# Keeping a residual sum in PSUM through its normalisation, fewer zero products, and a reordered front in a Mamba and mixture-of-experts block

### Which function is being tuned?

```python
def _L0_attn_ref(x, ...):                     # the caller passes layernorm(x)
    residual = x
    xn = x * rsqrt(mean(square(x)) + RMS_EPS) * norm_scale
    u, z = split(xn @ in_proj_w + in_proj_b, 2)
    u = silu(causal_depthwise_conv1d(u, conv_kernel, conv_bias))     # 4 taps
    dt = (u @ dt_in_w + dt_in_b) @ dt_out_w + dt_out_b + dt_bias
    dt = clip(softplus(dt), 0.001, 0.1)
    b, c = tanh(u @ b_proj_w + b_proj_b), tanh(u @ c_proj_w + c_proj_b)
    y = selective_scan(u, dt, b, c, -exp(a_log), d)    # h = exp(dt*a)*h + dt*u*b; y = sum(h*c) + u*d
    y = y * silu(z)
    return residual + y @ out_proj_w + out_proj_b

x = x + layernorm(_L0_attn_ref(layernorm(x), ...))     # x: (4, 1024, 128), inner 256, 16 states
x = x + layernorm(_L0_ffn_ref(layernorm(x), Wg, W1, W2))   # 8 experts, top 2, relu, 128 -> 256 -> 128
```

### Which lines change?

The projection, which lies in PSUM, is overwritten there with the sum of projection and x0b (the scaled x with the output bias); `bn_stats` and the scaling that makes xc read that place, where they read a copy `r` in SBUF. The zero products asked for around the residual sum of j = 0 go from 14 to 7, those of j = 1 stay at 8; both pieces stand in the same step, so 22 become 15. In the front, the conv bias product of BEFORE's half 1 opens its accumulation ahead of the four shifted products and takes the place of two zero products; half 1's tanh and silu go before half 0's; `u_conv` lies in PSUM and ScalarE makes it from the product itself, with the bias of u joined to that of the convolution; the turn of OWN's x goes behind rcb on TensorE, `onehot` behind the tanh on ScalarE, and the scaling that gives x0b moves from VectorE to GpSimd. The silu of OWN's half 1 goes from step 1 to step 2.

```diff
     TRANSPOSED_B = (3, 5, 7, 9, 11, 13, 15)
+    U_ORDER = (tuple(range(H))[::-1], tuple(range(H)))
     OPEN = 3
...
     BANK_TOKENS = T // H
-    KEEP = (14, 8)
+    KEEP = (7, 8)
...
         u_plain = hs[:, 0:T + HALO]
-        u_conv = hc[:, 0:T]
         wplain = hc[:, T:T + P]
...
         CB = [GA[:, T:2 * T], ps("CB", T)[:, :]]
+        u_conv = CB[1]
         EO = [GB, GA[:, 0:T], CB[0], CB[1]]
...
             sem(n) for n in ("e_exp", "e_square", "dt_soft", "dt_half", "dt_ready", "later_ready", "dtu_first", "dtu_ready"))
-        shift_ready = sem("shift_ready")
+        shift_ready, bias_joined = sem("shift_ready"), sem("bias_joined")
         dtu_second, hc_first, y_bank = sem("dtu_second"), sem("hc_first"), sem("y_bank")
...
                              ALU.mult, ALU.mult).then_inc(wz_ready, 1)
+            pool.wait_ge(x_centered, 1)
+            pool.wait_ge(rstd_done["x"], 2)
+            for t in range(TT):
+                last = gp.tensor_scalar(tile(x0b, t), tile(xt[OWN], t), rs["x"][OWN][:, t:t + 1], 1.0, ALU.mult, ALU.mult)
+            last.then_inc(x0_ready, 1)
+            pool.wait_ge(x0_ready, 1)
+            pool.wait_ge(out_centered, 1)
+            pool.wait_ge(dt_ready, 1)
+            gp.tensor_tensor(tiles(x0b[:, :]), tiles(x0b[:, :]),
+                             rest("bout").unsqueeze(1).to_broadcast([P, TT, d_model]), ALU.add).then_inc(x0b_ready, 1)
+
...
-            pool.wait_ge(x0_ready, 1)
-            pool.wait_ge(out_centered, 1)
-            gp.tensor_tensor(tiles(x0b[:, :]), tiles(x0b[:, :]),
-                             rest("bout").unsqueeze(1).to_broadcast([P, TT, d_model]), ALU.add).then_inc(x0b_ready, 1)
             for s in range(states):
...
-            OWN_PIECES = [(0, lambda: u_half(OWN, 0)), (1, lambda: u_half(OWN, 1)), (4, lambda: projections(OWN)),
+            OWN_PIECES = [(0, lambda: u_half(OWN, 0)), (2, lambda: u_half(OWN, 1)), (4, lambda: projections(OWN)),
                           (6, high_c),
...
             act.wait_ge(first_loaded, 16)
+            ac.activation(first("bias_conv", 0, 1), first("bias_u", 0, 1), ACT.Identity, scale=first("tap", HALO, 1),
+                          bias=first("bias_conv", 0, 1)).then_inc(bias_joined, 1)
             ac.activation(wplain[:, :], first("win", 0, P), ACT.Copy, scale=first("nscale")).then_inc(wplain_ready, 1)
...
             ac.activation(u_plain[:, 0:T], half(GA, 0), ACT.Identity, bias=first("bias_u", 0, 1)).then_inc(u_plain_taken, 1)
-            act.wait_ge(u_plain_taken, 1)
-            ac.activation(u_conv, u_plain[:, 0:T], ACT.Identity, scale=first("tap", HALO, 1),
+            act.wait_ge(bias_joined, 1)
+            ac.activation(u_conv, half(GA, 0), ACT.Identity, scale=first("tap", HALO, 1),
                           bias=first("bias_conv", 0, 1)).then_inc(tap_done, 1)
...
             ac.activation(rest("w_rcb"), rest("w_rcb"), ACT.Copy, scale=0.5).then_inc(w_ready, 1)
+            act.wait_ge(a_exp, 1)
+            ac.activation(rest("a_log"), rest("a_log"), ACT.Copy, scale=-1.0).then_inc(a_ready, 1)
+            for h in U_ORDER[BEFORE]:
+                u_half(BEFORE, h)
             ac.activation(onehot[:, :].rearrange("p (s m) -> p s m", s=states),
                           rest("pick").unsqueeze(2).to_broadcast([P, states, P]), ACT.Copy).then_inc(onehot_ready, 1)
-            act.wait_ge(a_exp, 1)
-            ac.activation(rest("a_log"), rest("a_log"), ACT.Copy, scale=-1.0).then_inc(a_ready, 1)
-            for h in range(H):
-                u_half(BEFORE, h)
-            take_xnT(OWN)
             projections(BEFORE)
...
                 soft_dt(h)
+            take_xnT(OWN)
             act.wait_ge(b_first, 1)
...
+            def add_bias_u(c, h, **flags):
+                pe.wait_ge(cbias_ready, 1)
+                return mm(half(GU[c], h), cbias[0:taps + 1, h * P:(h + 1) * P],
+                          trow[0:taps + 1, 2 * inner + c * T:2 * inner + (c + 1) * T], **flags)
+
...
                 pe.wait_ge(wu_ready, 1)
-                pe.wait_ge(cbias_ready, 1)
                 pe.wait_ge(xnT_taken, c + 1)
...
                     at = k if c else HALO - k
-                    mm(half(GU[c], h), wu[:, k * inner + h * P:k * inner + (h + 1) * P], xnT[c][:, at:at + T],
-                       start=k == 0, stop=False)
-                mm(half(GU[c], h), cbias[0:taps + 1, h * P:(h + 1) * P],
-                   trow[0:taps + 1, 2 * inner + c * T:2 * inner + (c + 1) * T], start=False, stop=True).then_inc(u_done, 1)
+                    last = mm(half(GU[c], h), wu[:, k * inner + h * P:k * inner + (h + 1) * P], xnT[c][:, at:at + T],
+                       start=c == OWN and k == 0, stop=c == BEFORE and k == HALO)
+                if c == OWN:
+                    last = add_bias_u(c, h, start=False, stop=True)
+                last.then_inc(u_done, 1)
...
                     pe.wait_ge(rank_taken, c)
-                for h in range(H):
-                    pe.wait_ge(u2_ready, H * c + h + 1)
-                    last = mm(GB[:, :], rest("w_rcb", h * P, P), half(u2[c], h), start=h == 0, stop=h == H - 1)
+                for k, h in enumerate(U_ORDER[c]):
+                    pe.wait_ge(u2_ready, H * c + k + 1)
+                    last = mm(GB[:, :], rest("w_rcb", h * P, P), half(u2[c], h), start=k == 0, stop=k == H - 1)
                 last.then_inc(rcb_done, 1)
...
             transpose_x(BEFORE)
-            keep_clock(2, half(Y, 1))
+            add_bias_u(BEFORE, 1, start=True, stop=False)
             project_u_plain()
...
             keep_clock(2, half(Y, 1))
+            keep_clock(2, half(Y, 1))
+            project_rcb(BEFORE)
             transpose_x(OWN)
             keep_clock(2, half(Y, 1))
-            project_rcb(BEFORE)
-            keep_clock(5, half(Y, 1))
             project_dt(BEFORE)
...
             def silu_u(c, h):
-                dve.wait_ge(u_tanh, H * c + h + 1)
+                dve.wait_ge(u_tanh, H * c + U_ORDER[c].index(h) + 1)
                 ve.scalar_tensor_tensor(half(u2[c], h), half(th, h), 1.0, u_before_tanh(c, h),
...
             convolve()
+            for h in U_ORDER[BEFORE]:
+                silu_u(BEFORE, h)
             normalize_x(OWN)
-            for h in range(H):
-                silu_u(BEFORE, h)
-            dve.wait_ge(rest_loaded, 16)
-            ve.tensor_tensor(rest("bias_dt"), rest("bias_dt"), rest("bias_dt2"), ALU.add).then_inc(bias_ready, 1)
-            dve.wait_ge(bias_ready, 1)
-            ve.tensor_scalar(lo_dt[:, :], rest("bias_dt"), -1.0, ln_lo, ALU.mult, ALU.add)
-            ve.tensor_scalar(hi_dt[:, :], rest("bias_dt"), -1.0, ln_hi, ALU.mult, ALU.add).then_inc(bias_ready, 1)
-            normalize("x", OWN, TT, lambda t: tile(x0b, t), lambda t: tile(xt[OWN], t)).then_inc(x0_ready, 1)
             def center_out():
...
+            dve.wait_ge(rest_loaded, 16)
+            ve.tensor_tensor(rest("bias_dt"), rest("bias_dt"), rest("bias_dt2"), ALU.add).then_inc(bias_ready, 1)
             dve.wait_ge(rcb_done, 1)
...
                              ALU.mult).then_inc(rank_taken, 1)
+            dve.wait_ge(bias_ready, 1)
+            ve.tensor_scalar(lo_dt[:, :], rest("bias_dt"), -1.0, ln_lo, ALU.mult, ALU.add)
+            ve.tensor_scalar(hi_dt[:, :], rest("bias_dt"), -1.0, ln_hi, ALU.mult, ALU.add).then_inc(bias_ready, 1)
             center_out()
...
-            OWN_PIECES = [(0, lambda: silu_u(OWN, 0)), (1, lambda: silu_u(OWN, 1)), (6, lambda: clip_dt(0)),
+            OWN_PIECES = [(0, lambda: silu_u(OWN, 0)), (2, lambda: silu_u(OWN, 1)), (6, lambda: clip_dt(0)),
                           (6, lambda: clip_dt(1)), (9, lambda: exp_times(0)), (9, lambda: exp_times(1)),
...
                         dve.wait_ge(proj_done, tiles_to(j) + t + 1)
-                        ve.tensor_tensor(tile(r[j], t), projected(t), tile(part(x0b, j), t), ALU.add).then_inc(r_ready, 1)
+                        ve.tensor_tensor(projected(t), projected(t), tile(part(x0b, j), t), ALU.add).then_inc(r_ready, 1)
                     if t:
                         dve.wait_ge(r_ready, tiles_to(j) + t)
-                        last = ve.bn_stats(st["r"][j][:, 6 * (t - 1):6 * t], tile(r[j], t - 1))
+                        last = ve.bn_stats(st["r"][j][:, 6 * (t - 1):6 * t], projected(t - 1))
                 last.then_inc(bn["r"], 1)
...
                 dve.wait_ge(rstd_done["r"], j + 1)
-                scale_and_add("r", j, xc[j], r[j], part(xt[OWN], j), xc_ready)
+                for t in range(ST[j]):
+                    ve.scalar_tensor_tensor(tile(xc[j], t), projected(t), rs["r"][j][:, t:t + 1], tile(part(xt[OWN], j), t),
+                                            ALU.mult, ALU.add).then_inc(xc_ready, 1)
```

### Where does the old version spend its time?

How to read it: one execution, slowest core, us unless ns; L and a number is a source line. 1 busy time by engine, 2 the same in 40 slices (tenths; PEclk the granted TensorE clock), 3 DMA queues, 4 the chain that set the end, 5 groups by cost and what they waited for, 6 DMA issues and landing times.

```text
span 148.7 us, 2881 instructions; the slowest of 8 cores (147.0 to 148.7 us)
## 1 busy us (share of the span) xinstructions
PE 116.5 (78%) x600; PEld 77.3 (52%) x602; DVE 128.2 (86%) x303; ACT 96.3 (65%) x226; POOL 88.8 (60%) x87
## 2 busy tenths in 40 slices
PE   5989999997920084439978688878999999999960
PEld 1333443432400021319977577857468778879950
DVE  4498979899999999999799989897999989487872
ACT  3039488749999967898677996539058773432450
POOL 6308313399999996990999998998723000020043
PEclk9999999998885555555699999999999999999999
DMA  3730007999981699999600015542000000000002
GB/s 78 169 136 0 2 12 129 289 289 297 322 301 41 167 259 291 280 151 185 253 0 4 2 21 46 78 68 77 0 2 4 0 0 0 7 0 0 0 0 71
DMA packets 7259, 14.99 MB, mean 101 GB/s; under 512 B 534, under 2 KB 5270, under 8 KB 6220
## 3 DMA queue, kind: packets, MB, share of 16 engines
q1 hardware_dynamic: 7244, 14.83, 39.3%
HBM read 14.47 MB, written 0.36 MB: 100 GB/s over the span
## 4 chain that ended last, share of the span: by engine, by line
PE 47%; DVE 15%; ACT 15%; issue 13%; POOL 6%; ACTq 1%; POOLq 1%; DVEq 1%
PE HT L1050 7%; DVE hs L1312 6%; PE G L1062 6%; PE HT L879 5%; PE Y L846 5%; PE Y L856 4%; PE G L963 4%; ACT Y L750 3%; PE HT L856 3%; POOL db L598 3%; PE G L879 2%; DVE db L1292 2%; DVE dtu L1257 2%; PE HT L881 1%; PE G L904 1%
## 5 line engine op out<-in xcount | busy, mean ns | idle before, releaser
L564 POOL TENSOR_TENSOR db<-dtu,b_bc 128x1024 f32<-128x1024 f32 x9 | 21.1, 2353 | 2.2 <-DMA b_bc<-b_rows 2.2
L846 PE MATMUL Y<-fw,hc 128*128 128x128 f32 x128 | 20.2, 288 | 1.5 <-POOL hc L578 1.1
L846 PEld LDWEIGHTS Y<-fw,hc 128*128 128x128 f32 x128 | 16.0, 150 | 4.8 <-issue 3.7
L598 POOL TENSOR_TENSOR db<-dtu,b_bc 128x768 f32<-128x768 f32 x9 | 16.6, 1859 | 1.3 <-DVE dtu L1257 1.3
L1050 PE MATMUL HT<-xn1T,w_sb 128*128 128x384 f32 (+1 forms) x64 | 16.5, 383 | 0.3 <-ACT xn1T L773 0.3
L736 ACT ACTIVATE early<-dt,rw 128x128 f32<-128x128 f32 (+1 forms) x40 | 16.0, 466 | 0.0
L1312 DVE TENSOR_TENSOR_SCAN hs<-HT,db 128x770 f32<-128x770 f32 x8 | 14.0, 1751 | 0.3 <-issue 0.3
L802 ACT ACTIVATE hT<-HT 128x384 f32<-128x384 f32 x16 | 7.9, 492 | 9.8 <-PE HT L1050 9.8
L1312 DVE TENSOR_TENSOR_SCAN hs<-early,G 128x770 f32<-128x770 f32 x7 | 12.2, 1750 | 2.2 <-PE G L963 1.7
L1062 PE MATMUL G<-w_sb,hT 128*128 128x128 f32 x96 | 12.8, 278 | 0.0
L503 POOL TENSOR_TENSOR rs_r<-rs_r,neg_half 128x3 f32<-128x3 f32 (+1 forms) x2 | 1.4, 710 | 18.8 <-DVE rs_r L1106 18.8
(11 more groups left out here) (225 smaller groups left out, 293.2 us busy)
## 6 DMA issues: line engine op xcount, KB each, us to landing
b_bc<-b_rows SPq DMA_DIRECT2D x6, 1024.0 KB, 12.3
w_sb<-w SPq DMA_DIRECT2D x2, 1024.0 KB, 19.7
b_bc<-b_rows SPq DMA_DIRECT2D x2, 512.0 KB, 8.2
b_bc<-b_rows SPq DMA_DIRECT2D x3, 256.0 KB, 6.4
trow<-c_rows SPq DMA_DIRECT2D x4, 192.0 KB, 10.2
rw<-rest_w SPq DMA_DIRECT2D x1, 513.5 KB, 6.5
dtu<-c_rows SPq DMA_DIRECT2D x1, 512.0 KB, 11.1
u_own<-c_rows SPq DMA_DIRECT2D x1, 512.0 KB, 16.2
```

The lines of the kernel that those rows point to most:

```text
L564: last = gp.tensor_tensor(halves(big(db, s)), halves(dtu[BEFORE][:, :]), b_bc[:, s * T:(s + 1) * T].unsqueeze(1).to_broadcast([P, H, T]), ...
L598: gp.tensor_tensor(halves(flat_db(n))[:, :, 1:], of_sub(dtu[OWN], j), part(b_bc[:, s * T:(s + 1) * T], j).unsqueeze(1).to_broadcast([P, H, ...
L846: return mm(dst, src, first("ident"), start=start, stop=stop, is_transpose=True)
```

### How fast was the old version?

| | before |
|---|---|
| time, median of 3 runs | 150.26 us (149.97 to 150.3) |
| profiled execution, its own time | 150.54 us |
| span of the slowest core in it | 148.7 us |
| spans of the 8 cores | 147.0 to 148.7 us |
| granted TensorE clock, mean of each core | 0.886 to 0.902 |
| busy in the span | TensorE 116.5, VectorE 128.2, ScalarE 96.3, GpSimd 88.8 us |
| chain that ended last | TensorE 47%, VectorE 15%, ScalarE 15%, issue 13%, GpSimd 6% |

### Did it help?

Run time went down by 0.65%.

| | before | after |
|---|---|---|
| time, median | 150.31 us (6 runs: five from 149.97 to 150.32, one of 160.71) | 149.22 us (148.77 to 149.63, 6 runs) |
| ratio of the runs | | 0.9935, 95% interval 0.9918 to 0.9952 |
| span of the slowest core, profiled | 148.7 us | 147.6 us |

The change made the kernel faster by 0.65%, about 1.0 us, where 2.7 us were forecast.

The account below looks back on a forecast made before the run. The front was taken as one chain to rcb and dt, with VectorE and GpSimd filled behind it, the later stage as bound by TensorE: 150.3 - 1.3 (front) - 1.4 (later stage) = 147.6 us, range 146.5 to 149.2.

Parts of the forecast that it names:

- the front's term: Front, x to rcb and dt: reordering brings rcb 1.3 us earlier, counted in full at the end.
- its lead of 1.4 us: Later stage: seven fewer zero products and quicker xc start TensorE's transposes near 106.8 instead of 108.29.
- TensorE is nearly full: Behind the zero products: TensorE is busy for 20.42 of 20.70 us, so the 1.4 us reach the end.
- The term of 1.4 us: Later stage, residual sum: 15 zero products and xc from PSUM gain 1.4 us at the end.
- The front's rcb: End of the front: one half's product behind the last silu, rcb's end near 17.5 instead of 18.8.
- A shift of the front passes through: Behind the front: VectorE nearly filled (12.63 of 13.00 us), GpSimd filled, so 1.3 us counts in full.
- named as a risk: Front: GpSimd's x0b scaling slows VectorE's normalisation; with xc still 0.73 us each and late transposes, 150.8 us; slower 0.07.

### Why was the prediction wrong?

The forecast was 147.6 us, a gain of 2.7: 1.3 from the front and 1.4 from the residual sum with its zero products, both carried in full to the end. Measured were 149.22 us, a gain of 1.0 with an interval of 0.7 to 1.2; the forecast's range ended at 149.2. The direction was right, rcb did come sooner, and TensorE and xc did get their lead in the later stage. What failed is the size of the front's term and, in both parts, how much reaches the end.

**Main cause: in the later stage TensorE's lead did not reach the end, because GpSimd's products held VectorE up and TensorE then waited for VectorE.** The forecast said that TensorE, busy for 20.42 of 20.70 us behind the zero products, would carry its lead of 1.4 us to the end (its own times, 108.29 and 106.8, give 1.5). TensorE did get the lead: the first expert product came 1.85 us after the first xc instead of 3.37, a gain of 1.52. The three scalings of xc, forecast at 0.29 us each, took 0.95 together, instead of 2.20. But the rank step of the last tokens, a landmark 28 us later, came only 0.60 us sooner. VectorE was busy for 18.25 us in the same 20.70, and of its 1.25 us won in xc most was lost at once: the four GpSimd products that had stretched xc now stretched VectorE's next product with c and scan to 0.88 and 1.21 us, where others take 0.39 and 0.68. The chain of waits then goes through VectorE for 3.6 us. With two of these four products made earlier, in GpSimd's idle time, product and scan took 0.39 and 0.68, TensorE's start stayed at 1.85 us, and the stretch from the first xc to the rank step fell from 27.93 to 27.02 us, where it had been 28.53 before the change: the whole of TensorE's 1.5 us. With the old 22 zero products put back it was 28.52 again, so seven zero products of 1.5 us were worth 0.6 in the kernel as changed. With the sum back in SBUF and 15 zero products it was 28.41. The failed step is reading "TensorE is nearly full" as "the others can follow": the row that showed it also showed VectorE nearly full, and the forecast moved a contention off xc without asking what would meet it next. The term of 1.4 us was worth 0.60.

**The front's rcb: 0.78 us instead of 1.3.** The forecast let only one half's product, 0.98 us, stand behind the last silu. VectorE's second silu follows the first by 0.61 us, less than that product, so the whole 1.96 us stand behind the first silu, which ended at 15.89. rcb ended at 17.99 on that core, not 17.5. The convolution, forecast to start a little earlier, ended at 15.09 instead of 15.14 on average. It no longer mattered.

**"A shift of the front passes through": partly.** Of the 0.78 us, 0.57 reached the dtu product of OWN, 38 us later. The forecast argued from VectorE and GpSimd being full in a later window, and left out TensorE's u products of OWN. These started no earlier than before, at 22.64 us on average against 22.58: the change itself puts the turn of OWN's x behind rcb and its copy on ScalarE behind the activations for dt, so they start 4.58 us behind rcb's end instead of 3.76, after a wait of 0.66 us for that copy. On all 40 cores read of the six kernels with the new front the dtu product of OWN starts 33.23 to 33.28 us after them; on the 16 with the old front it took 33.77 to 34.03, because there another chain, through VectorE's work on dt, was the longer one. What the forecast named as a risk, GpSimd's scaling of x0b beside VectorE's normalisation of the own x, stretched the latter from 0.87 to 1.16 us, and rcb's product hid it. GpSimd's bias addition, which it did not name, stretched VectorE's dtu product from 0.67 to 1.70 us and brought VectorE's first share of BEFORE's state 0.21 us later behind rcb. It cost nothing at the end: without that addition the first share came 1.03 us sooner, but the dtu product of OWN did not move. That the u products of OWN are what holds it is read from the constant 33.24 us and from the chain of waits on core 1 of the changed kernel, which goes through that copy and those products. No run puts the turn of x back in its old place, so it is not tested.

**A part that the forecast did not have: a pause that had been hidden, +0.35 us, and a second fall of the clock.** With the waits counted too, VectorE's queue pauses for 0.40 to 0.41 us between its 315th and 316th entry, in every kernel. Before, a long scan was running meanwhile on every core. With four instructions and a wait fewer in the queue, the pause lay ahead of the tenth scan, and 0.38 us of idle time appeared there on 28 of the 32 cores read in the five traces with the new front and the shorter queue; the other four idled ahead of the eighth scan, one of them at both places. The shortest stretch from the first scan to the taking of y rose from 36.53 to 36.88 us. On some cores the granted clock then fell to 1.2 GHz (0.50) for about 3 us, and the stretch became 37.9 to 38.3. The windows of the changed kernel, core 1, and behind them those of the kernel with four tiny instructions added, core 0 (length, then TensorE's busy time and instructions, weight loads, VectorE, ScalarE, GpSimd; clock):

```profile
82.00:84.00 2.00, 0.71 (x6) 0.50 (x6) 1.90 (x2) 2.00 (x6) 2.00 (x2) 1.00 0.01 4
84.00:86.00 2.00, 2.00 (x13) 2.00 (x14) 1.51 (x1) 1.67 (x7) 2.00 (x2) 0.75 0.00 0
86.00:88.00 2.00, 2.00 (x11) 1.85 (x10) 1.32 (x1) 1.94 (x6) 1.99 (x2) 0.50 0.76 48
```

```profile
82.00:84.00 2.00, 1.06 (x10) 0.85 (x9) 2.00 (x2) 2.00 (x7) 2.00 (x2) 1.00 0.00 0
84.00:86.00 2.00, 1.89 (x17) 1.64 (x17) 1.47 (x2) 2.00 (x6) 2.00 (x3) 1.00 0.25 74
```

TensorE had been busy for 0.71 of 2 us ahead of the fall, against 1.06 where the scan came on time. The fall shows on 14 of these 28 cores, on none of the other four, and on none of the 24 in the three traces without the idle time (the kernel before, the change's later part with the old front, and the changed kernel with the added instructions). The time is that of the slowest of eight cores, and in the changed kernel's trace the slowest is the one core with the fall. The added instructions took both away, and the stretch fell by 0.44 us on average, while rcb ended 0.20 us later. That the idle time brings about the fall rests on this count and on one kernel, and how much time both cost together is open: 0.24 us of the average core, with ratios that overlap. Where the fall was more frequent nothing of the front's gain was left: with the old 22 zero products put back, three of six cores had it, the stretch took 37.60 us on average, and the cores averaged 147.70 us, as the kernel before did (147.69).

The mean of the cores sums to this: -0.78 + 0.21 in the front, +0.42 among the scans (0.35 of it on every core; the rest is the fall on one core and, ahead of the sixth scan, waits that differ from core to core in both kernels), -0.60 behind the residual sum, and -0.35 in the stage ahead of the first scan. Together -1.09 us on the average core, where the measured time of the slowest core fell by 1.0. That last -0.35 us was in no term of the forecast either. Its stage is 3.86 us on every core of the two profiles plus the duration of VectorE's dtu product of OWN, which runs beside a GpSimd product and takes 1.74 to 2.69 us, 2.22 on average before and 1.87 after. In the six traces with the new front that average is 1.79 to 2.01, in the two with the old one 2.18 and 2.22, so in these eight traces it goes with the new front; why, no run tests. Without this gain, which nobody had forecast, the result would have been further from the forecast.

### What carries over to other kernels?

When one engine is nearly full in a stage, look at how far behind it the next one is before counting a gain in full; two chains of 28.5 and 27.9 us give 0.6 us, whatever is taken off the first, until what stretches the second is moved too. A contention between VectorE and GpSimd isn't removed by moving one operand to PSUM while GpSimd's work stays where it is: find the next VectorE instruction with two SBUF inputs that will meet it, or move GpSimd's work into its own idle time, which here gave 0.9 us more in that stage for one changed constant. When work is put in a new order, ask of each piece that was moved back who waits for it: here the turn of x, moved behind rcb, kept the next products from starting any sooner. Cut a kernel's trace into stages by landmarks on every core: stages that repeat to 0.03 us settle questions that the times, with an interval of 0.3%, leave open.

### What did the runs show of the hardware?

- VectorE's dtu product of 128x512 with both inputs in SBUF took 1.70 us while GpSimd's addition in SBUF was under way and 0.67 without it. That addition took 2.24 us when it was issued 0.05 us after a scan of VectorE over dt and zeros had started, and 1.28 otherwise: by their times each waited for the other in turn. The Trainium skill, page "SBUF — State Buffer", section "SBUF: two separate sides", calls the shared pair of ports an exclusive lock held for a whole instruction; the durations agree with that to 0.3 us: behind the scan's end at 22.84 the addition's usual 1.28 us would end at 24.12, and it ended at 23.90.
- VectorE's queue, waits counted, paused for 0.40 to 0.41 us between its 315th and 316th entry on all 56 cores read, in eight kernels. Where a scan was running it cost nothing. Four instructions of 128x1 and a wait, added 70 us earlier, moved it under a scan and removed an idle time of 0.38 us that 28 of 32 cores had shown without them: it stood on none of eight.
- The granted clock fell from 2.4 to 1.2 GHz near 84 us on some cores and not on others in one execution of one program, with TensorE busy for 0.71 of the 2 us ahead on a core with the fall (core 1 of the changed kernel) and also on a core without (core 3).
